# Dense experts in three layers of one kernel: TensorE's order of up- and down-projections, by twos in place of one by one

### What does this kernel compute?

```python
def _L0_ffn_ref(x, gate_w, gate_b, W1, b1, W2, b2):      # 8 experts, 128 -> 512 -> 128
    gate_logits = xf @ gate_w + gate_b
    top_vals, top_idx = jax.lax.top_k(gate_logits, TOP_K)
    ...
    def body(acc, params):
        W1e, b1e, W2e, b2e, we = params
        h = jax.nn.silu(xf @ W1e + b1e)
        y = h @ W2e + b2e
        return (acc + we[:, None] * y, None)
```

### Which lines change?

In each window (one expert) TensorE now takes the up-projections of units u and u + 1 (u even), then the down-projections of units u - 4 and u - 3. What each of them waits for, the buffers, and the orders of ScalarE, VectorE and GpSimd stay as they were.

```diff
                 def window(e, s, first=False, last=False):
-                    for u in range(U):
-                        up_proj(e, s, u, first)
-                        if u >= LAG:
-                            down_proj(e, s, u - LAG)
-                        elif not first:
-                            down_proj(e - 1, 1 - s, u - LAG + U)
+                    for pair in range(0, U, 2):
+                        for u in (pair, pair + 1):
+                            up_proj(e, s, u, first)
+                        for u in (pair, pair + 1):
+                            if u >= LAG:
+                                down_proj(e, s, u - LAG)
+                            elif not first:
+                                down_proj(e - 1, 1 - s, u - LAG + U)
                     if b2 is not None and isinstance(e, int) and e == 1:
```

### Where does the old version spend its time?

How to read it: one execution, slowest core, us unless ns; L and a number is a source line. 1 busy time by engine, 2 the same in 40 slices (tenths; PEclk the granted TensorE clock), 3 DMA queues, 4 the chain that set the end, 5 groups by cost and what they waited for, 6 DMA issues and landing times. The chain is left out here.

```text
span 2270.1 us, 32704 instructions
## 1 busy us (share of the span) xinstructions
PE 1907.3 (84%) x10140; PEld 1242.8 (55%) x10140; DVE 1661.7 (73%) x3145; ACT 1233.2 (54%) x2190; POOL 963.4 (42%) x1603
## 2 busy tenths in 40 slices
PE   5999999995999689995899995589879999997460
PEld 4555555553777434443677774368655655654360
DVE  4777777775999556665899994679967777775742
ACT  3666666663888535554455553445566666662330
POOL 4466666663222123233112200124357777774436
PEclk8999999996999859896899996689989999999585
DMA  4032323322220000000211100034303333333352
GB/s 152 9 30 28 30 29 29 29 24 39 98 70 28 7 4 1 1 1 25 82 53 53 37 1 3 8 128 146 111 17 29 36 32 33 36 30 24 140 148 66
DMA packets 109312, 104.80 MB, mean 46 GB/s; under 512 B 23277, under 2 KB 90664, under 8 KB 108522
## 3 DMA queue, kind: packets, MB, share of 16 engines
q1 hardware_dynamic: 105834, 94.61, 21.2%
q0 software_dynamic: 3328, 8.33, 1.2%
HBM read 74.36 MB, written 11.80 MB: 38 GB/s over the span
## 5 line engine op out<-in xcount | busy, mean ns | idle before, releaser
L774 ACT ACTIVATE probs_t<-p_ps 128x512 f32<-128x512 f32 (+3 forms) x512 | 258.3, 517 | 214.2 <-PE p_ps L650 198.0
L840 DVE TENSOR_REDUCE neg_max<-s_ps 128x1 fp32r<-128x512 f32 (+3 forms) x512 | 296.5, 579 | 70.1 <-PE s_ps L633 43.5
L1734 DVE TENSOR_TENSOR a_low_e<-weighed_e,a_high_e 128x512 fp32r<-128x512 f32 (+1 forms) x324 | 254.9, 787 | 0.3
L664 PE MATMUL o_ps<-probs_t,v 128*64 128x512 f32 (+3 forms) x1024 | 234.4, 537 | 2.3 <-POOL probs_t L526 2.1
L1653 ACT CAST a_high_e<-weighed_e 128x512 fp32r<-128x512 f32 (+1 forms) x324 | 199.2, 615 | 32.2 <-DVE weighed_e L1729 31.7
L646 PE MATMUL p_ps<-q_parts,k_parts_a 128*128 128x512 f32 (+3 forms) x512 | 216.4, 423 | 0.0
L91 PE MATMUL up_ps<-h_high_e,w_high_e 128*128 128x512 f32 (+1 forms) x520 | 209.3, 402 | 2.1 <-DVE product_e L1717 2.0
L1434 POOL TENSOR_TENSOR w_high_e<-w_slot_e,zeros 128x256 fp32r<-128x256 f32 (+3 forms) x49 | 61.9, 1263 | 342.5 <-PE up_ps L93 256.4
L93 PE MATMUL up_ps<-h_high_e,w_low_e 128*128 128x512 f32 (+1 forms) x520 | 206.2, 396 | 0.0
L92 PE MATMUL up_ps<-h_low_e,w_high_e 128*128 128x512 f32 (+1 forms) x520 | 206.1, 396 | 0.0
L630 PE MATMUL s_ps<-k_parts_a,q_parts 128*128 128x512 f32 (+3 forms) x512 | 184.1, 360 | 11.8 <-DVE z_inverse L854 11.5
(11 more groups left out here) (375 smaller groups left out, 4504.1 us busy)
## 6 DMA issues: line engine op xcount, KB each, us to landing
g_slot_e<-g_rows SPq DMA_DIRECT2D x66, 512.0 KB, 3.8
h_feat<-z_inverse SPq DMA_DIRECT2D x512, 32.0 KB, 2.8
slots_in<-zeros SPq DMA_DIRECT2D x16, 256.0 KB, 4.5
wq_slot<-l_wq SPq DMA_DIRECT2D x64, 64.0 KB, 2.3
wk_slot<-l_wk SPq DMA_DIRECT2D x64, 64.0 KB, 2.0
w_slot_e<-l_w SPq DMA_DIRECT2D x16, 256.0 KB, 2.9
sl_w<-l_w SPq DMA_DIRECT2D x4, 1024.0 KB, 9.6
se_xb<-slots_in SPq DMA_DIRECT2D x16, 256.0 KB, 4.8
```

Of the source, the lines that this page charges most:

```text
L664: mm = pe.matmul(o_ps[half(h), g % 2, seen(c)], core.v[:, batch(g) * Q + c, f:f + DV], pt[:, j % 4, c, seen(c)], start=c == 0, stop=c == Q ...
L774: act.activation(pt[:, j % 4, i, seen(i)], p_ps[:, i % 2, seen(i)], ACT.Exp).then_inc(probs.sem, 1)
L840: dve.tensor_reduce(nm[:, j % 2, i:i + 1], s_ps[:, i % 2, 0:keys(i)], AX_X, ALU.max, negate=True)\
L1734: dve.tensor_tensor(a_lo[:, u % 4, :], a_f[:, u % 4, :], a_hi[:, u % 4, :].bitcast(F32), ALU.subtract)\
```

### What were the times without the change?

| | before |
|---|---|
| median of 3 runs | 2272.22 us (2270.25 to 2273.25) |
| the profiled execution: time, span | 2271.83 us, 2270.1 us |
| PE busy | 1907.3 us (84%), 10140 matmuls |
| DVE (VectorE) busy | 1661.7 us (73%), 3145 instructions |
| ACT (ScalarE) busy | 1233.2 us (54%) |
| POOL (GpSimd) busy | 963.4 us (42%) |

### What did the forecast say?

It took TensorE and VectorE as both nearly full, with no work removed. Terms of +7.5, -3.5 and -2 us gave net +2 to +3 us, so 2275 us, range 2256 to 2291 us.

### What happened to the run time?

The kernel needs nearly the same time, 0.28% more.

The median is 2278.1 us (2275.22 to 2281.49, 10 runs) against 2271.78 us for the kernel before (2269.42 to 2273.25, 10 runs on the same chip). The ratio is 1.0028, 95% interval 1.0018 to 1.0038: slower by 6.3 us. The profiled execution has a span of 2274.1 us.

What follows compares the result with a forecast made beforehand.

Steps and rivals of the forecast that it cites:

- no change: Whole kernel: the case that the time stays within 0.2% of the kernel before, chance 0.40.
- slower: Whole kernel: the case that the change makes it slower, chance 0.35.
- What makes VectorE late: VectorE falls behind beside GpSimd's weight split: a `low` took 1.78 us and held TensorE for 0.40 us.
- The step from tolerance to time: Gated layers, a pair's second up-projection: 0.6 us less tolerance, half lost per expert, 25 x 0.3 = +7.5 us.
- a saving from the relaxed waits: Down-projections waiting for `low`: their later place saves about a tenth of 36.7 us, -3.5 us.
- The earlier last up-projection: End of each of three stages: the last up-projection starts one down-projection (0.7 us) earlier, -2 us.
- the fuller engine of that layer: First layer: VectorE is fuller, with two instructions of 0.70 us per unit against 1.44 us of matmuls.

### Why was the prediction right in its mechanism and short in its size?

I had predicted 2275 us, 2256 to 2291 us, with "no change" a little likelier than "slower". Measured were 2278.1 us against 2271.8 us before, slower by 0.28%. The range held a gain of 16 us as well as a loss of 19 us, so that the time lies in it says little; what can be judged is the mechanism and the terms of the sum.

Three VectorE instructions of a unit matter here: `product` reads the buffer of an up-projection and frees it, `weigh` and `low` follow, and a down-projection waits for `low`. The split is GpSimd's cutting of the next expert's weights into high and low parts. The gated layers are the second and third, whose up-projections have two PSUM buffers; the first layer has four.

**The main cause.** The pair order makes the second of two up-projections wait for a PSUM buffer that VectorE has not freed yet. With two buffers the waits of weight loads for `product` rose from 2.9 us in 2 places to 23.8 us in 36 (35 of them at the second up-projection of a pair), and the second and third layer took 242.3 and 127.9 us where they had taken 238.8 and 123.5 us: +7.9 us. Given a third buffer, the pairs cost nothing there (238.6 against 238.5 us and 122.6 against 123.4 us for the one by one order). With the pairs in the first layer alone the kernel took 2266.43 us, ratio 0.9986 to the kernel before, and the gated layers took the times of before.

**What makes VectorE late.** I said that it falls behind beside GpSimd's weight split. That held: with the split cut to one column for all experts but the first two of each layer, the pairs cost nothing by stage with two buffers either (232.1 against 232.0 us, 122.6 against 123.5 us; the kernels' medians, 2256.29 and 2253.67 us, have overlapping intervals). In the trace after the change 31 of the 36 waits come within 8 us after a `weigh` or `low` of 1.16 to 2.17 us in place of 0.68. Both are needed for the loss, the short deadline and the late VectorE.

**The step from tolerance to time.** I said that a pair's second up-projection needs its buffer 1.43 us after the first while VectorE frees it 2.03 us later, that this takes 0.6 us of tolerance, and that half of it is lost per expert of the gated layers: +7.5 us. The two layers lost 7.9 us. The estimate of one half was a guess, and that it came out was luck; by layer it is 3.5 us over 7 experts (0.5 us each) and 4.4 us over 15 (0.3 us each).

**The step that failed: a saving from the relaxed waits.** I took 3.5 us off, a tenth of 36.7 us, because down-projections would wait less for `low`. The 36.7 us were read too high: they add 24.5 us of weight loads in 31 places and 12.3 us of the matmuls behind them in 16 places, nearly all the same places. By that count the waits fell to 21.9 us, far more than a tenth, but only the first layer shows a gain. There the weight loads' waits fell from 8.1 to 6.7 us and the matmuls' from 3.6 to 1.6 us, and the layer took 181.2 us in place of 183.6. In the second layer it was worth nothing: with three buffers, where no new wait stands against it, the pairs took 238.6 us and the one by one order 238.5 us, and the weight loads' waits for `low` were 13.1 and 13.6 us.

The order says why the layers may differ. In a pair only the first down-projection moves back, behind one more up-projection; the second one keeps its place. Before the change 14 of the second layer's 16 waits of weight loads for `low` (13.0 of 13.9 us) stood at units that become the second of a pair, and with three buffers and pairs 14 still do (12.2 us). In the first layer only 6 of 12 did (2.3 of 8.1 us). So the question to ask of a wait was not only how long it is, but whether its deadline moves. This is read from the traces; no run isolated it.

**The earlier last up-projection.** I counted 0.7 us in each of three stages, 2 us in all, because the last up-projection starts one down-projection earlier. The last `weigh` of the first layer and the last `product` of the others came 0.2, 0.3 and 0.2 us nearer to the one before them, and in the third layer the time from there to the last copy of the sums stayed at 5.0 us. So 2.2 of the first layer's 2.4 us are gained along the way, where its waits for `low` became shorter. With the split cut two thirds of the gain are gone (178.0 us one by one, 177.2 us with pairs), and so are nearly all of these waits (0.7 and 1.1 us of weight loads). I had called VectorE the fuller engine of that layer; the numbers I gave, 1.44 us of matmuls per unit against 1.40 us of VectorE, say TensorE by a little.

**The sum.** Measured by parts: +7.9 us in the gated layers and -2.4 us in the first, +5.5 us, beside 6.3 us by the medians. I had +7.5 us and 5.5 us of savings, and the savings that can be seen by stage in the changed kernel are 2.4 us. Where no loss stood against it, with three buffers or with little split, the third layer gained another 0.8 us.

### What carries over to other kernels?

With two buffers between two engines, doing two of the filling steps in a row brings the second one's deadline forward by a whole step of the other kind (here three matmuls, 0.7 us); see first how late the engine that frees them runs at its worst, not on the average. Where the buffers are enough the same order is free or better: keep a change of order in the stages whose buffers allow it (the pairs in the first layer alone gave 0.9986). Before a relaxed wait is counted as a saving, look which instructions the waits belong to, and whether the new order moves those. Taking most of GpSimd's split away from beside VectorE moved this kernel by 16 us where the order moved it by 6.

### What did the runs show of the hardware that was not expected?

GpSimd's split was known to slow VectorE (a `low` of 1.78 us in place of 0.68). It goes the other way too. In the first layer after the change, while VectorE runs without a gap, one half of the split stood for 10.41 us:

```profile
641.12 0.68 DVE L1731 TENSOR_TENSOR weighed_e<-activated_e,g_slot_e 128x512 f32<-128x512 f32 x1
...
641.31 10.41 POOL L1434 TENSOR_TENSOR w_high_e<-w_slot_e,zeros 128x512 fp32r<-128x512 f32 x1 [3.68 <-PE y_ps L93]
...
641.72 0.68 DVE L1736 TENSOR_TENSOR a_low_e<-weighed_e,a_high_e 128x512 fp32r<-128x512 f32 x1
...
642.32 0.68 DVE L1731 TENSOR_TENSOR weighed_e<-activated_e,g_slot_e 128x512 f32<-128x512 f32 x1
```

The same instruction in the kernel before:

```profile
641.10 1.39 POOL L1434 TENSOR_TENSOR w_high_e<-w_slot_e,zeros 128x512 fp32r<-128x512 f32 x1 [3.08 <-PE y_ps L93]
```

The next GpSimd instruction, which needs its result, starts at 651.81 after the change, so the long time is not only a rough record, and VectorE kept its 0.68 us with 0.60 us from start to start until 650.15. Four of the nine such instructions between 619 and 720 us took 3.98 to 10.41 us, some 25 of the 38 us by which GpSimd's busy time rose. Such long ones stand in the three traces with pairs in the first layer and the full split, four to six in each, and in none of the other four.

The Trainium skill, page "SBUF — State Buffer", section "Who interferes with whom", says that VectorE and GpSimd share a port pair as an exclusive lock and that "Issue order, not op shape, decides who blocks." The trace agrees in both directions: `low` at 1.78 against 0.68 us, GpSimd's split at 10.41 against 1.39 us. That a row of VectorE instructions, 15 here, seems to keep GpSimd out for as long as it lasts, and not for one instruction alone, is the trace's own; why some splits meet this and others do not, no run shows.
